# Split queries stored by dimension then part, in three stores, with plain-row transfers and a reordered SyncE step

### Which function is being tuned?

```python
query = heads(ct_q @ Wu_q_w + Wu_q_b) + heads(_rope(ct_q @ Wq_r_w + Wq_r_b, cos, sin))
key = heads(ct_kv @ Wu_k_w + Wu_k_b) + heads(_rope(x @ Wk_r_w + Wk_r_b, cos, sin))
attn = softmax(jnp.einsum('bhqd,bhkd->bhqk', query, key) / scale)
out = jnp.einsum('bhqk,bhkd->bhqd', attn, value)        # then Wo, residual, layer norm
for e in range(24):                                     # top 2 of 24 experts
    out = out + cw[:, e:e+1] * (gelu(xt @ w1[e] + b1[e]) @ w2[e] + b2[e])
```

### What does the change do?

In DRAM the split queries lie by dimension, then part, then head and token, instead of part first. Each part is stored as soon as it is there, so queries take three stores and keys one, where one store held all six. Each query transfer of the spread then reads 24 consecutive rows. In SyncE's step, `load_few` follows the weight load, two query stores come before `store_inverse`, and the third query store and the key store follow the third maxima transfer.

```diff
+        STORED = 16 * (NP + 1)
-            def store_parts(m):
+            def store_queries(m, parts):
+                read = known_count(sp, m * SPREAD)
+                for i in parts:
+                    wait(sp, (part1_done, part2_done, part3_done)[i], known_count(sp, m + 1))
+                    for half in range(2):
+                        wait(sp, spread_in[half], read)
+                    sp.dma_start(query_parts()[i], qkp[:, 0, i, :]).then_inc(stored_parts, 16)
+            def store_keys(m):
                 done, read = known_count(sp, m + 1), known_count(sp, m * SPREAD)
                 wait(sp, part3_done, done)
                 for half in range(2):
                     wait(sp, spread_in[half], read)
-                sp.dma_start(parts_out.rearrange("z i (p s) -> p (z i) s", s=S),
-                             qkp[:, :, :, :].rearrange("p z i s -> p (z i) s")).then_inc(stored_parts, 16)
+                sp.dma_start(parts_out[1].rearrange("i (p s) -> p i s", s=S), qkp[:, 1, :, :]).then_inc(stored_parts, 16)
+            def query_parts():
+                return parts_out[0].rearrange("i x -> (i x)").rearrange("(d i f) -> i d f", d=HD, i=NP)
...
+            def spread_queries(s, half):
+                hs, fs = heads_of(half)
+                q = parts_out[0].rearrange("i x -> (i x)").rearrange("(r f) -> r f", r=HD * NP)
                 w = NP * HD
                 for i in range(NP):
-                    sp.dma_start(qrows[s][w * i:w * (i + 1), hs, :],
-                                 q.rearrange("i (d f) -> d i f", d=HD)[:, :, fs]).then_inc(spread_in[half], 16)
+                    sp.dma_start(qrows[s][w * i:w * (i + 1), hs, :], q[:, fs]).then_inc(spread_in[half], 16)
...
                 if held.attend:
                     add_maxima(*turning(b, s, 0))
-                if held.weigh:
-                    load_few(b - 1)
...
+                if held.weigh:
+                    load_few(b - 1)
                 if held.attend:
                     add_maxima(*turning(b, s, 1))
+                if held.project:
+                    store_queries(b + 2, range(2))
                 if held.weigh:
                     store_inverse(b - 1)
-                if held.project:
-                    store_parts(b + 2)
                 if held.lead:
                     add_maxima(*turning(b, s, 2))
+                if held.project:
+                    store_queries(b + 2, range(2, NP))
+                    store_keys(b + 2)
                 if held.weigh:
                     load_weighed(b - 1)
...
-                wait(act, stored_parts, b * 16)
+                wait(act, stored_parts, b * STORED)
```

More of the change, by code:

```diff
@@ L434, in store_parts @@
                     wait(sp, spread_in[half], read)
-                sp.dma_start(parts_out.rearrange("z i (p s) -> p (z i) s", s=S),
-                             qkp[:, :, :, :].rearrange("p z i s -> p (z i) s")).then_inc(stored_parts, 16)
-            def spread_rows(m, s, half):
-                stores, scored = known_count(sp, (m + 1) * 16), known_count(sp, (m - 2) * H + (half + 1) * HALF)
+                sp.dma_start(parts_out[1].rearrange("i (p s) -> p i s", s=S), qkp[:, 1, :, :]).then_inc(stored_parts, 16)
@@ L441, in spread_rows, with heads_of, spread_keys @@
+            def query_parts():
+                return parts_out[0].rearrange("i x -> (i x)").rearrange("(d i f) -> i d f", d=HD, i=NP)
+            def heads_of(half):
+                return slice(half * HALF, (half + 1) * HALF), slice(half * HALF * S, (half + 1) * HALF * S)
+            def spread_keys(m, s, half):
+                stores, scored = known_count(sp, (m + 1) * STORED), known_count(sp, (m - 2) * H + (half + 1) * HALF)
                 wait(sp, stored_parts, stores)
                 wait(sp, s2_full, scored)
-                q, k = parts_out[0], parts_out[1]
@@ L444, in spread_rows @@
-                w = NP * HD
[L445 to L449, removed]
+                hs, fs = heads_of(half)
+                sp.dma_start(krows[s][0:KR, hs, :],
+                             parts_out[1].rearrange("i (d f) -> (i d) f", d=HD)[:, None, fs].broadcast_to([NP * HD, NP, HALF * S])
+                             ).then_inc(spread_in[half], 16)
@@ L450, in spread_rows @@
+            def spread_queries(s, half):
+                hs, fs = heads_of(half)
+                q = parts_out[0].rearrange("i x -> (i x)").rearrange("(r f) -> r f", r=HD * NP)
+                w = NP * HD
                 for i in range(NP):
-                    sp.dma_start(qrows[s][w * i:w * (i + 1), hs, :],
-                                 q.rearrange("i (d f) -> d i f", d=HD)[:, :, fs]).then_inc(spread_in[half], 16)
+                    sp.dma_start(qrows[s][w * i:w * (i + 1), hs, :], q[:, fs]).then_inc(spread_in[half], 16)
@@ L454, in add_maxima, with spread_rows @@
+            def spread_rows(m, s, half):
+                spread_keys(m, s, half)
+                spread_queries(s, half)
             def add_maxima(m, s, j):
@@ L518, in step @@
                     return
-                if held.lead and not (known and b == 0):
-                    spread_rows(b + 1, 1 - s, 1)
+                far = held.lead and not (known and b == 0)
+                if far:
+                    spread_keys(b + 1, 1 - s, 1)
+                    spread_queries(1 - s, 1)
                 if held.weigh:
@@ L584, in load_last @@
                 sp.dma_start(outT[:, :], weighed_rows()[:, S:(HD + 1) * S]).then_inc(nums_in, 16)
-            store_parts(0)
+            store_queries(0, range(NP))
+            store_keys(0)
             sp.wait_ge(neg_st, 2)
@@ L590, in _ @@
             unused_weights(0)
-            store_parts(1)
+            store_queries(1, range(NP))
+            store_keys(1)
             add_maxima(0, 0, 0)
```

### What did one profiled run look like?

The page is one execution under the profiler, slowest core; times in us unless marked ns, Lnnn a source line. Parts: engine busy times, 40 slices in busy tenths (PEclk is TensorE's granted clock), DMA queues, the critical chain, the costliest instruction groups (busy, mean ns, idle before and its releaser), DMA issues.

```text
span 588.0 us, 16885 instructions
## 1 busy us (share of the span) xinstructions
PE 531.6 (90%) x4434; PEld 394.5 (67%) x4435; DVE 388.3 (66%) x1177; ACT 343.1 (58%) x879; POOL 341.9 (58%) x619
## 2 busy tenths in 40 slices
PE   8799898989999999999999898687699998999985
PEld 6565555556556655665566466687599998999941
DVE  7697689578778877987787736455345554555516
ACT  2247676667677677777766655343245554655535
POOL 6556574677677766776774536455445544655520
PEclk9899999799999999999999979898699999999998
DMA  7445555445454454445445375121422221222039
GB/s 230 140 137 171 165 162 152 130 142 160 146 151 147 138 166 141 146 148 161 149 132 165 83 255 154 55 65 43 175 65 70 61 58 54 63 59 62 5 119 311
DMA packets 66450, 75.51 MB, mean 128 GB/s; under 512 B 11939, under 2 KB 52908, under 8 KB 66017
## 3 DMA queue, kind: packets, MB, share of 16 engines
q1 hardware_dynamic: 60160, 62.13, 35.5%
q0 software_dynamic: 5152, 10.70, 5.2%
q10 hardware_dynamic: 1088, 2.10, 1.1%
HBM read 50.99 MB, written 25.08 MB: 129 GB/s over the span
## 4 chain that ended last, share of the span: by engine, by line
PE 58%; issue 8%; DMA 7%; POOL 6%; SPq 5%; DVE 5%; ACT 3%; another core or an unknown queue 2%; ACTq 1%; POOLq 0%; DVEq 0%
PE s L916 12%; PE s L924 12%; PE pv L673 7%; PE s L642 7%; PE s L661 5%; DVE mx L1146 3%; PE pb L698 2%; PE pb L714 2%; SPq L451 2%; DMA w<-mrow 2%; DMA w<-results 2%; PE pb L699 1%; DMA w<-parts_out 1%; POOL dispatched L1734 1%
## 5 line engine op out<-in xcount | busy, mean ns | idle before, releaser
L1146 DVE TENSOR_REDUCE mx<-s 128x2 f32<-128x512 f32 x256 | 172.7, 685 | 66.2 <-PE s L642 63.9
L965 ACT ACTIVATE pr<-s 128x512 f32<-128x512 f32 x256 | 147.1, 590 | 81.6 <-PE s L661 74.3
L1121 ACT ACTIVATE pr<-s,wts 128x128 f32<-128x128 f32 x352 | 100.5, 369 | 97.9 <-PE s L916 73.6
L1852 POOL DMA_INDIRECT results<-pr,ridx x88 | 95.3, 1083 | 88.3 <-DVE pr L1317 52.4
L661 PE MATMUL s<-w 75*128 75x256 bf16 x512 | 99.7, 276 | 11.7 <-DMA w<-mrow 5.4
L924 PE MATMUL s<-w,pr 128*128 x704 | 96.2, 281 | 10.3 <-ACT pr L1121 8.4
L642 PE MATMUL s<-w 72*128 72x256 bf16 x512 | 99.6, 276 | 4.9 <-DVE mx L1146 3.9
L924 PEld LDWEIGHTS s<-w,pr 128*128 128x128 f32 x704 | 88.2, 197 | 11.7 <-issue 11.7
L1734 POOL DMA_INDIRECT dispatched<-pay,pos x64 | 63.9, 999 | 31.8 <-issue 11.3
L642 PEld LDWEIGHTS s<-w 72*128 72x128 bf16 x512 | 40.9, 100 | 46.3 <-DVE mx L1146 28.9
L673 PE MATMUL pv<-pr,vm 128*32 128x256 f32 x1024 | 70.6, 394 | 0.5 <-ACT pr L965 0.5
(11 more groups left out here) (233 smaller groups left out, 836.0 us busy)
## 6 DMA issues: line engine op xcount, KB each, us to landing
w<-in_w SPq DMA_DIRECT2D x20, 512.0 KB, 3.8
w<-parts_out SPq DMA_DIRECT2D x32, 288.0 KB
w<-parts_out SPq DMA_DIRECT2D x96, 96.0 KB
parts_out<-qkp SPq DMA_DIRECT2D x16, 384.0 KB
tin<-dispatched SPq DMA_DIRECT2D x88, 66.0 KB
weighed_out<-weighed_sb SPq DMA_DIRECT2D x16, 256.0 KB
w<-results SPq DMA_DIRECT2D x7, 512.0 KB, 7.9
outT<-weighed_out SPq DMA_DIRECT2D x16, 128.0 KB
```

Source lines behind the costliest of these rows:

```text
L965: nc.scalar.activation(pr[h // NG % 2][:, h % NG, :, :], s2[h % 2][:, :, :], ACT.Exp, scale=SCALE).then_inc(exp_done, 1)
L1121: last = nc.scalar.activation(hT[t.pair][:, c, :], hps[t.pair][:, :, :].rearrange("p a s -> p (a s)")[:, c * P:(c + 1) * P], ACT.Gelu, bia ...
L1146: nc.vector.tensor_reduce(mx[j % 2][:, :, g], s1[h % 2][:, :, :], AX.X, ALU.max).then_inc(max_done, 1)
L1852: nc.gpsimd.indirect_dma_start(results, bass.IndirectOffsetOnAxis(ap=ridx[t.slot][:, 0:1], axis=0), yo[t.slot], None, bounds_check=TOPK * ...
```

### What were the times without the change?

| what | value |
|---|---|
| median of 3 runs | 592.12 us (583.15 to 596.09) |
| profiled execution | 589.87 us |
| its span | 588.0 us |
| mean granted clock of TensorE | 0.964 |
| TensorE busy | 531.6 us (90%) |
| VectorE busy | 388.3 us (66%) |
| ScalarE busy | 343.1 us (58%) |
| GpSimd busy | 341.9 us (58%) |
| main DMA queue, share of 16 engines | 35.5% |

### What was predicted before the run?

TensorE was taken to set the attention loop's step; about 2 us of added waits for spread rows against about 2 us recovered, with the opening under 1 us, summed to about zero: 591 us, range 582 to 603 us.

### Faster or slower?

The edit cost 0.59% of the run time.

The changed kernel takes 591.68 us in the median of 26 runs (586.82 to 600.90), the kernel before 589.11 us (583.15 to 596.09). The ratio is 1.0059, with a 95% interval of 1.0030 to 1.0088: slower by 0.6%, about 3.5 us (0.0059 x 589.11). Ratios leave out slow runs, which are those more than 1.5% above the fastest run of the same kernel; where most runs of a kernel are slow, its medians are given instead.

A forecast was written before the change was run, and what follows sets the result against it.

The forecast's parts named there:

- That TensorE sets the loop: Attention loop: TensorE sets the step, busy for 18.87 us of 19.80 us.
- The delay of the first spread: End of a loop step: the last store ends near 171.9 us, so the spread begins 1.5 us later, about 174 us.
- What the plain transfers give back: Query transfers of the spread, 2.09 us before: shorter issues may give back about 0.8 us per half.
- The price of a store: SyncE's step: three added store issues cost about 0.37 us each, as the present store.
- the slack: TensorE's wait for spread rows: a 0.7 us delay is just about absorbed; perhaps 0.1 to 0.2 us per step shows.
- earlier maxima and lighter queues: Loop waits on transfers: these may recover about 2 us of 6.1 us, against 2 us of added waits.
- The opening: Opening of the kernel, before the loop: gains or loses under 1 us.
- The way to a slower kernel: Loop: query issues stay 0.65 us, the whole 1.5 us arrives, TensorE stands 0.9 us in 14 steps: 605 us; slower 0.15.
- Dearer plain rows: Follow-up rival, queries' DRAM layout: plain rows' packets cost time (mean 4 KB packet 233 ns after, 208 before); no chance given.
- Four stores in place of one: Follow-up rival, SyncE's stores of parts: the fourfold store makes the slowdown, ratio staying 1.003 to 1.009; no chance given.
- The moved load of the few sums: Follow-up rival, SyncE's step: the weight load ahead delays sums and maxima; undoing it returns 0.998 to 1.002; no chance given.
- The clock: Follow-up rival, whole kernel: the changed kernel's mean granted clock is lower by 0.004 or more; no chance given.

### Why the prediction missed

**The main cause.** The changed kernel is slower by 0.6% (1.0059, 1.0030 to 1.0088) because its last query store and its key store are issued behind the third transfer of the row maxima. SyncE issues in one fixed order, and the maxima are ready later than the third part. In one step that part was ready at 165.55 us and its store went out at 167.74 us. In the kernel before, the store was issued while SyncE had to wait for the maxima anyway; now two store issues stand between the maxima and the spread (the transfers that read the parts back) and take 1.19 us, and the spread also waits until the last store has landed. So its rows reach TensorE late. With these two stores put ahead of the maxima, and all else of the change kept, the ratio to the kernel before was 0.9963 (0.9923 to 1.0004), and TensorE's waits for the spread rows between 60 and 310 us were 1.7 us in place of 8.1. With the single store of the kernel before put behind the maxima, and nothing else changed, the median was 609.29 us beside 593.12 us; part of that came with a lower clock, but a run of it at a granted clock of 0.967 took 599.72 us, where five runs of the kernel before at 0.966 to 0.970 took 588.49 to 593.12 us.

**The number: near by luck.** The forecast was 591 us, no change, and 591.68 us was measured. It was counted from 592.12 us, the median of three runs; over 26 runs the kernel before takes 589.11 us. The forecast of no change missed a slowdown of 0.6% that is clear of the noise.

**That TensorE sets the loop: right.** A step at full clock is 19.74 us before and 19.97 us after, and TensorE is busy for 18.8 us (131.73 / 7) and 18.7 us of it. The added 0.23 us per step over some 13 full steps is 3.0 us, near the measured 3.5 us.

**The delay of the first spread: right.** The late stores were said to hold up the issue of the spread's first half by 1.5 us. Counted from a step's first exponential, the spread's first issue went from 17.06 to 18.45 us in the mean of six steps, 1.39 us later.

**What the plain transfers give back: right for the issue, too high for the landing.** Forecast were 0.8 us per half, from shorter issues. The issue of a query transfer went from 649 to 364 ns (medians), and a half of the spread was issued in 2.20 us where it took 2.95, a gain of 0.75 us. But the rows did not land sooner by as much: by the semaphore records of the traces, the last row of the first half landed 6.26 us after the first issue before and 5.93 us after, in the mean of the same six steps, a gain of 0.33 us. So the rows came 1.06 us later in the step (1.39 - 0.33), where the forecast left 0.7 us. The Trainium skill, "DMA: Bandwidth & Descriptors", section "Why a DMA increments its semaphore by 16 and not by 1", says that such a transfer uses the largest number of engines up to 16 that divides the slowest dimension of both sides. By it, as an estimate, the old form (8 by 3 rows into 24 partitions) would use 8 engines and the new one (24 into 24) 12. The traces agree: most first halves have 40 semaphore increments before and 52 after, 12 more for three query transfers.

**The price of a store: too low.** Each of the added stores was taken to cost SyncE 0.37 us, as the old single store. A query store took 0.61 us to issue (median of 48), the key store 0.39 us.

**The step that failed: the slack.** The prediction said that a delay of 0.7 us "is just about absorbed", leaving a wait of 0.1 to 0.2 us per step and 2 us over the loop, and that earlier maxima and lighter queues would give as much back. Its own figures left no such slack: TensorE wanted the rows 4.2 us after their last issue, and a store that it took as a measure landed 4.1 us after its issue, which leaves 0.1 us. The trace of the kernel before shows what there was: in the same six steps the rows landed 0.27 to 1.12 us before the score that reads them began, 0.82 us in the mean. A delay of 1.06 us is more than that in four of the six steps and in the mean. The waits for the spread rows rose by 7.4 us between 60 and 310 us (0.7 to 8.1), where 2 us were forecast, and those for the maxima fell by 3.7 (5.4 to 1.7), where the prediction counted on about 2 us. By these two rows the sum was not zero but 3.7 us for the worse. They are not the whole sum: waits for ScalarE's exponentials and VectorE's maxima fell from 8.2 to 4.5 us in the same window, in which the kernel before also ran for a while at the lower clock (0.91 in the mean from 100 to 140 us, 1.00 in the changed kernel). The steps at full clock, 0.23 us longer, are the fairer measure. The queues did not become lighter: the packets of the main one took 37.8% of the 16 engines' span, 35.5% before.

**The opening: right.** It was to gain or lose under 1 us; the first exponential began at 35.05 us, 35.75 before.

**The way to a slower kernel: right in direction, not in its condition.** The prediction's rival was that the query issues stay at 0.65 us and the whole delay arrives, for 605 us. The issues did become shorter. With the old layout and transfers put back and the stores left late, where that condition holds, the kernel took 602.43 us.

**Rivals that fell.** Dearer plain rows: with the old layout and transfers put back, and the late stores kept, the kernel was slower still (1.0174, 1.0118 to 1.0231). Four stores in place of one: they are in the kernel with the early stores, which is not slower. The moved load of the few sums: put back alone, it gave 1.0128 (1.0070 to 1.0186) and so is no cure. The clock: beside the kernel before on one chip the changed kernel measured 1.0067 (1.0019 to 1.0114) at a mean granted clock of 0.9615 against 0.9616.

**What stays open.** With old rows and early stores together the medians were 589.97 and 591.30 us, and six steps at full clock in one profile took 19.53 us each (117.20 / 6), against 19.78 us (98.90 / 5) with plain rows and early stores. The new layout may cost a little once nothing waits for its rows; no run isolates that well enough. Why the load of the few sums, put back, gave more than the changed kernel's own ratio is open too; in its profile the clock was 0.50 from 60 to 75 us, behind a wait of 2.2 us, and whether the move or chance made that fall is not shown.

### What carries over to other kernels?

On an engine that issues transfers in order, put a store directly behind the moment its data is ready, ahead of anything that becomes ready later, above all when a long read back hangs on it. Before calling a delay absorbed, look up in several steps when that very transfer lands and when its reader begins: here the slack was 0.27 to 1.12 us. A shorter issue is not an equally earlier landing: here 0.75 us of issue gave 0.33 us. A faster form of transfer is worth its gain only while something waits for it: in this kernel it showed with late stores (1.0174 without it, 1.0059 with it), and no gain from it could be seen with early ones.

### What was not expected of the hardware?

A late transfer early in the loop can cost more than its wait. In the changed kernel with the old layout and transfers, TensorE was busy for 1.23 us of the 5 us from 60 to 65 us, with one wait of 3.8 us for the maxima, and the granted clock was 0.79 there and 0.53 in the next 5 us, so most of that time at the lower level of 1.2 GHz. The kernel before with its store moved late had a mean granted clock of 0.948 over six runs, against 0.960 over 17 runs of the kernel before beside it. In the changed kernel with the load of the few sums put back, TensorE was busy for 2.84 us from 55 to 60 us, and the clock was 0.50 in the 15 us behind it. Not every such gap was followed by a fall: the changed kernel was busy for 3.25 us from 55 to 60 us and the clock stayed at 1.00 in the 5 us behind it.

A store's issue time followed its form more than its size. The old single store of 384 KB took 0.37 us to issue; each of the three query stores of 64 KB took 0.61 us (median of 48) with the queries stored by dimension, then part, and 0.35 us with the queries laid out part first again. So the new layout costs SyncE about 0.26 us in each of three stores and saves 0.285 us in each of six query transfers per step.
